# Edge sort of a graph attention kernel: the histogram over nodes by runs of 64, the lookup pass's one-hots edge by edge, and zero stores and a weight load at other places in the queue

## What was changed

The histogram counts by runs of 64 nodes: one-hots of the low 6 bits (64 columns) against one-hots of the rest (50 columns, made batch by batch in `hiH`), and two matmuls merge the 64 x 50 counts to 128 x 25. The integer digits for it come first on VectorE, and what the second pass needs (`s_f`, `b_f`, `hiA` and the like) is made after the histogram. In the second pass a batch's low one-hots are made by eight `tensor_scalar` operations in a layout [edge, node], where one `tensor_tensor` in the layout [node, edge] stood. In the DMA queue, the zero stores to `node_sums` go one after each block's table stores, and the zero rows of the query table and the load of `W1s` go behind the last block; the table stores and their readers no longer count the zero rows. The load of `xs` goes ahead of that of `t_i`. Transposes and matmuls read `loB[k][:, j, :]`. Names of unused semaphores are dropped.

```diff
+    HALF_LO, HALF_HI, HALF_SHIFT = P // 2, 2 * NB, 6
...
-        loB = [sb(f"loB{n}", [EP, P, TB], BF16) for n in range(2)]
-        lo_no = sb("lo_no", [EP, P, TB], BF16)
+        hiH = [sb(f"hiH{n}", [EP, TB, HALF_HI], BF16) for n in range(2)]
+        sel = sb("sel", [HALF_LO, P])
+        loB = [sb(f"loB{n}", [EP, TB, P], BF16) for n in range(2)]
+        lo_no = sb("lo_no", [EP, HALF_LO, TB], BF16)
+        lo_seq = sb("lo_seq", [EP, P], BF16)
...
+        def lo_inner(k):
+            return loB[k][:, 0:TB // 2, :].rearrange("p j n -> p (j n)").rearrange("p (n j) -> p n j", j=TB)
...
-            engine.wait_ge(S["kv_stored"], 48 * NB + 16)
-            engine.wait_ge(S["cleared"], 16 * (NB + 1))
+            engine.wait_ge(S["kv_stored"], 48 * NB)
+            engine.wait_ge(S["cleared"], 16 * (NB + 2))
...
-            for k in range(KD):
-                sp.dma_start(W1s[:, k, :].rearrange("p (e h) -> p e h", h=HID),
-                             W1[:, k * P:(k + 1) * P, :].rearrange("e p h -> p e h")).then_inc(S["ex_w"], 16)
...
-            sp.wait_ge(S["zwide_ready"], 1)
-            for b in range(NB + 1):
-                sp.dma_start(sums_dram[b * P:(b + 1) * P, :], zwide[:, :]).then_inc(S["cleared"], 16)
-            sp.dma_start(q_dram[NODES:NODES + P, :], zwide[:, 0:KW]).then_inc(S["kv_stored"], 16)
-
             def in_parts(rows):
                 return rows.bitcast(BF16).rearrange("n (a c) -> n a c", c=DH)
 
-            with sp.Fori(0, NB - 1) as t:
+
+            def store_block(t):
                 sp.wait_ge(S["qkp3"], t + 1)
                 sp.dma_start(kv_dram[bass.ds(t * P, P), KW:KV], kvrow[:, :]).then_inc(S["kv_stored"], 16)
                 sp.dma_start(in_parts(kv_dram[bass.ds(t * P, P), 0:KW]), qkp[:, :, DH:2 * DH]).then_inc(S["kv_stored"], 16)
                 sp.dma_start(in_parts(q_dram[bass.ds(t * P, P), :]), qkp[:, :, 0:DH]).then_inc(S["kv_stored"], 16)
+                sp.dma_start(sums_dram[bass.ds(t * P, P), :], zwide[:, :]).then_inc(S["cleared"], 16)
+
+            sp.wait_ge(S["zwide_ready"], 1)
+            with sp.Fori(0, NB - 1) as t:
+                store_block(t)
             sp.wait_ge(S["qkp3"], NB)
             sp.dma_start(kv_dram[(NB - 1) * P:N, KW:KV], kvrow[0:TAIL, :]).then_inc(S["kv_stored"], 16)
             sp.dma_start(in_parts(kv_dram[(NB - 1) * P:N, 0:KW]), qkp[0:TAIL, :, DH:2 * DH]).then_inc(S["kv_stored"], 16)
             sp.dma_start(in_parts(q_dram[(NB - 1) * P:NODES, :]), qkp[:, :, 0:DH]).then_inc(S["kv_stored"], 16)
-
+            for rows in (sums_dram[(NB - 1) * P:NODES, :], sums_dram[NODES:NODES + P, :]):
+                sp.dma_start(rows, zwide[:, :]).then_inc(S["cleared"], 16)
+            sp.dma_start(q_dram[NODES:NODES + P, :], zwide[:, 0:KW]).then_inc(S["cleared"], 16)
+            for k in range(KD):
+                sp.dma_start(W1s[:, k, :].rearrange("p (e h) -> p e h", h=HID),
+                             W1[:, k * P:(k + 1) * P, :].rearrange("e p h -> p e h")).then_inc(S["ex_w"], 16)
...
             dve.wait_ge(S["in_src"], 48)
+            digits = [loBT[n][0:EP, 0:4, 0:EC // 4].bitcast(I32) for n in range(2)]
+            quarters = s_i[:, :].rearrange("p (a b) -> p a b", a=4)
+            half_lo, half_hi = srcb[:, 0, :], srcb[:, 1, :]
+            V.tensor_scalar(digits[0], quarters, HALF_LO - 1, None, ALU.bitwise_and).then_inc(S["chain"], 1)
+            V.tensor_scalar(digits[1], quarters, HALF_SHIFT, None, ALU.logical_shift_right).then_inc(S["chain"], 1)
+            dve.wait_ge(S["chain"], 2)
+            V.tensor_copy(half_lo.rearrange("p (a b) -> p a b", a=4), digits[0]).then_inc(S["chain"], 1)
+            V.tensor_copy(half_hi.rearrange("p (a b) -> p a b", a=4), digits[1]).then_inc(S["chain"], 1)
+            dve.wait_ge(S["chain"], 4)
+            dve.wait_ge(S["lo_ready"], 2)
+
+            def count_onehots(i, k):
+                lo, hi = (h[:, bass.ds(i * TB, TB)] for h in (half_lo, half_hi))
+                V.tensor_tensor(lo_inner(k), lo_no[:, :, :], lo.unsqueeze(1).to_broadcast([EP, HALF_LO, TB]), ALU.is_equal)
+                return V.tensor_tensor(hiH[k][:, :, :], lo_seq[:, None, 0:HALF_HI].to_broadcast([EP, TB, HALF_HI]),
+                                       hi.unsqueeze(2).to_broadcast([EP, TB, HALF_HI]), ALU.is_equal)
+
+
+            def pass1(i, k):
+                ge(dve, S["hist"], i - 1)
+                count_onehots(i, k).then_inc(S["onehot"], 1)
+
+            batches(dve, pass1)
+
+
             V.tensor_copy(s_f[:, :], s_i[:, :]).then_inc(S["chain"], 1)
-
-            V.tensor_scalar(loBT[0][0:EP, 0:4, 0:EC // 4].bitcast(I32), s_i[:, :].rearrange("p (a b) -> p a b", a=4), P - 1, None,
-                            ALU.bitwise_and).then_inc(S["chain"], 1)
-            V.tensor_scalar(loBT[1][0:EP, 0:4, 0:EC // 4].bitcast(I32), s_i[:, :].rearrange("p (a b) -> p a b", a=4), SHIFT, None,
-                            ALU.logical_shift_right).then_inc(S["chain"], 1)
-            dve.wait_ge(S["chain"], 3)
-            V.tensor_copy(b_f[:, :].rearrange("p (a b) -> p a b", a=4), loBT[0][0:EP, 0:4, 0:EC // 4].bitcast(I32)).then_inc(S["chain"], 1)
-            dve.wait_ge(S["consts"], 9)
+            V.tensor_scalar(digits[0], quarters, P - 1, None, ALU.bitwise_and).then_inc(S["chain"], 1)
+            V.tensor_scalar(digits[1], quarters, SHIFT, None, ALU.logical_shift_right).then_inc(S["chain"], 1)
+            dve.wait_ge(S["chain"], 7)
+            V.tensor_copy(b_f[:, :].rearrange("p (a b) -> p a b", a=4), digits[0]).then_inc(S["chain"], 1)
+            hi_b, lo_b = same[:, :, :].rearrange("p a b -> p (a b)")[:, 0:EC], srcb[:, 0, :]
+            V.tensor_copy(hi_b.rearrange("p (a b) -> p a b", a=4), digits[1]).then_inc(S["chain"], 1)
+            dve.wait_ge(S["consts"], 11)
             V.tensor_copy(identb[:, :], ident[:, :]).then_inc(S["identb_ready"], 1)
-            hi_b, lo_b = same[:, :, :].rearrange("p a b -> p (a b)")[:, 0:EC], srcb[:, 0, :]
-            V.tensor_copy(hi_b.rearrange("p (a b) -> p a b", a=4), loBT[1][0:EP, 0:4, 0:EC // 4].bitcast(I32)).then_inc(S["chain"], 1)
-            dve.wait_ge(S["chain"], 5)
+            dve.wait_ge(S["chain"], 9)
             V.tensor_copy(lo_b, b_f[:, :]).then_inc(S["lo_ready"], 1)
             V.tensor_tensor(srcb[:, 1, :], s_f[:, :], b_f[:, :], ALU.subtract)
             for a in range(NB):
                 V.tensor_scalar(hiA[:, a, :], hi_b, float(a), None, ALU.is_equal).then_inc(S["a_ready"], 1)
-            dve.wait_ge(S["lo_ready"], 2)
-
-            def onehot(i, k):
-                first = i * TB
-                cols = lo_b[:, first:first + TB] if isinstance(i, int) else lo_b[:, bass.ds(first, TB)]
-                return V.tensor_tensor(loB[k][:, :, :], lo_no[:, :, :],
-                                       cols.unsqueeze(1).to_broadcast([EP, P, TB]), ALU.is_equal)
-
-
-            def pass1(i, k):
-                ge(dve, S["hist"], i - 1)
-                onehot(i, k).then_inc(S["onehot"], 1)
-
-            batches(dve, pass1)
-
 
             dve.wait_ge(S["hist"], NBATCH)
-            V.tensor_scalar(full_i[:, :], bank[7][:, 0:NB], float(G - 1), None, ALU.add).then_inc(S["full"], 1)
-            dve.wait_ge(S["full"], 1)
+            V.tensor_copy(cnt[1][0:HALF_LO, 0:2, :].rearrange("p a b -> p (a b)"), bank[7][0:HALF_LO, 0:HALF_HI]).then_inc(S["full"], 1)
+            dve.wait_ge(S["hist_whole"], 1)
+            V.tensor_scalar(full_i[:, :], bank[7][:, 256:256 + NB], float(G - 1), None, ALU.add).then_inc(S["full"], 1)
...
-                ge(dve, S["kv_stored"], 48 * t + 16)
+                ge(dve, S["kv_stored"], 48 * t)
...
-                onehot(i, k).then_inc(S["loB_ready"], 1)
+                for j in range(TB):
+                    ins = V.tensor_scalar(loB[k][:, j, :], lo_seq[:, :], b_f[:, bass.ds(i * TB + j, 1)], None, ALU.is_equal)
+                ins.then_inc(S["loB_ready"], 1)
...
-            pe.wait_ge(S["a_ready"], NB)
-
             def histogram(i, k):
                 pe.wait_ge(S["onehot"], i + 1)
                 for j in range(TB):
-                    mm = T.matmul(bank[7][:, 0:NB], loB[k][:, :, j],
-                                  hiA[:, :, bass.ds(i * TB + j, 1)].rearrange("p n a -> p (n a)"),
+                    mm = T.matmul(bank[7][0:HALF_LO, 0:HALF_HI], lo_inner(k)[:, :, j], hiH[k][:, j, :],
                                   start=(isinstance(i, int) and i == 0 and j == 0),
                                   stop=(isinstance(i, int) and i == NBATCH - 1 and j == TB - 1), skip_group_check=True)
                 mm.then_inc(S["hist"], 1)
 
             batches(pe, histogram)
-            pe.wait_ge(S["consts"], 9)
+            pe.wait_ge(S["consts"], 11)
+
+            pe.wait_ge(S["full"], 1)
+            runs = cnt[1][0:HALF_LO, 0:2, :].rearrange("p a b -> p (a b)")
+            T.matmul(bank[7][:, 256:256 + NB], ident[0:HALF_LO, :], runs[:, 0:HALF_HI:2], start=True, stop=False, skip_group_check=True)
```

(58 more changed lines are left out.)

## The computation

```python
def gnn(x, edge_index, edge_attr, ...):       # x: 3125 x 256, E = 50000 edges, 18 attributes, H = 16 heads, D = 8
    qkv = layernorm(x) @ Wqkv + bqkv
    q, k, v = ...                             # per node
    s, t = edge_index                         # edges come sorted by t (dst), not by s (src)
    ke = k[t] + (edge_attr @ Wk_rpe + bk_rpe)
    qe = q[s] * SCALE + (edge_attr @ Wq_rpe + bq_rpe)
    attn = segment_softmax(einsum('ehd,ehd->eh', qe, ke), s, n)
    return segment_sum(v[t] * attn[..., None], s, n)
x = x + gnn(...)
x = x + moe_ffn(layernorm(x))                 # 8 experts, top 2, hidden 512
```

## Where the time went without the edit

| what | value |
|---|---|
| time, median of 3 | 1688.1 us |
| the profiled execution's own time | 1685.55 us |
| its span | 1683.7 us |
| PE / VectorE (DVE) / ScalarE (ACT) / GpSimd (POOL) busy | 79% / 63% / 41% / 61% |
| granted TensorE clock, mean | 0.825 |
| scatter issues, L607, 392 | 401.7 us busy, mean 1025 ns |
| idle of GpSimd before them | 217.4 us, 115.6 of it "issue" |
| load of W1s, 2 x 2048 KB | 16.0 us from issue to landing |
| window 13 to 78 us: PE / DVE busy, clock, DMA share, rate | 54.36 / 35.18 us, 1.00, 1.03, 337 GB/s |
| window 94 to 600 us: PE / DVE / POOL busy, clock, DMA share | 376.59 / 323.45 / 376.12 us, 0.62, 0.13 |

### Its profile

One profiled execution on the slowest core, in us unless ns is written; L12 is line 12 of the kernel. 1 busy time (PEld: TensorE's weight loads), 2 busy tenths in 40 slices (PEclk: granted clock), 3 DMA queues, 4 the chain that ended last, 5 costly groups with the idle time before them and its releaser, 6 DMA issues.

```text
span 1683.7 us, 36706 instructions
## 1 busy us (share of the span) xinstructions
PE 1331.0 (79%) x8040; PEld 1015.8 (60%) x8041; DVE 1058.4 (63%) x3637; ACT 682.1 (41%) x2296; POOL 1025.3 (61%) x1032
## 2 busy tenths in 40 slices
PE   5838787877777756999999999999992436999996
PEld 5736666665666534677777777777771433666664
DVE  6566666666666654677687777777773652555553
ACT  4413222222222215566566666666650542222221
POOL 1057777777777777777777777777760472333332
PEclk9966655566666657999999999999996557999999
DMA  8931111111111117889988888888864432333332
GB/s 245 391 117 45 39 38 35 39 39 35 39 39 39 38 46 220 272 277 281 279 261 255 254 256 253 254 256 254 252 205 137 154 119 73 52 54 55 54 54 28
DMA packets 188961, 245.46 MB, mean 146 GB/s; under 512 B 66620, under 2 KB 155564, under 8 KB 188520
## 3 DMA queue, kind: packets, MB, share of 16 engines
q0 software_dynamic: 55024, 138.30, 29.6%
q1 hardware_dynamic: 133880, 106.60, 20.7%
HBM read 171.11 MB, written 74.72 MB: 146 GB/s over the span
## 4 chain that ended last, share of the span: by engine, by line
PE 36%; POOL 20%; issue 13%; DMA 13%; DVE 9%; SPq 5%; ACT 2%; DVEq 0%; POOLq 0%; ACTq 0%
POOL sorted_edges L607 12%; DMA kv<-kv_table,rec 7%; PE bank L1596 7%; POOL kv L622 7%; PE bank L1689 7%; PE bank L1705 6%; PE bank L1574 3%; PE bank L1571 3%; DMA sorted_edges<-recb,pos 3%; PE bank L1568 3%; SPq L432 3%; DVE same L801 2%; PE bank L1697 1%; PE bank L1555 1%; POOL routed_rows L652 1%
## 5 line engine op out<-in xcount | busy, mean ns | idle before, releaser
L622 POOL DMA_INDIRECT kv<-kv_table,rec x492 | 470.2, 956 | 155.6 <-issue 131.1
L607 POOL DMA_INDIRECT sorted_edges<-recb,pos x392 | 401.7, 1025 | 217.4 <-issue 115.6
L1596 PE MATMUL bank<-wv,ohw 128*128 128x272 f32 x984 | 249.6, 397 | 1.0 <-ACT sums L1338 1.0
L669 POOL DMA_INDIRECT out_x<-yt,dest x57 | 89.0, 1561 | 191.9 <-DVE yt L1197 137.5
L1596 PEld LDWEIGHTS bank<-wv,ohw 128*128 128x128 f32 x984 | 180.3, 193 | 34.1 <-issue 1.5
L948 DVE TENSOR_TENSOR wv<-kv,bank 128x1024 f32<-128x1024 f32 x123 | 148.8, 1210 | 0.3 <-ACT bank L1329 0.3
L1508 PEld LDWEIGHTS bank<-cnt,loBT 128*128 128x128 f32 x784 | 129.2, 258 | 9.8 <-issue 9.5
L1508 PE MATMUL bank<-cnt,loBT 128*128 128x25 f32 x784 | 133.2, 326 | 1.1 <-issue 0.9
L1568 PE MATMUL bank<-Wrpe,eaT 116*128 116x256 bf16 x492 | 97.1, 279 | 43.2 <-DMA kv<-kv_table,rec 36.9
L1689 PE MATMUL bank<-W1s,xtT 128*128 x228 | 115.7, 631 | 15.9 <-issue 9.1
L1571 PE MATMUL bank<-qw,ohT 128*128 128x256 bf16 x738 | 124.6, 278 | 0.0
(11 more groups left out here) (264 smaller groups left out, 2793.6 us busy)
## 6 DMA issues: line engine op xcount, KB each, us to landing
sorted_edges<-padrec SPq DMA_DIRECT2D x41, 360.0 KB
rec<-sorted_edges SPq DMA_DIRECT2D x123, 120.0 KB
node_sums<-sums SPq DMA_DIRECT2D x123, 119.0 KB
qw<-q_table SPq DMA_DIRECT2D x123, 96.0 KB
kv<-kv_table,rec POOLq DMA_INDIRECT x492
xt<-routed_rows SPq DMA_DIRECT2D x57, 130.0 KB, 2.1
sorted_edges<-recb,pos POOLq DMA_INDIRECT x392
W1s<-in_L_ffn_W SPq DMA_DIRECT2D x2, 2048.0 KB, 16.0
```

The source lines that it names most:

```text
L607: nc.gpsimd.indirect_dma_start(rec_dram, bass.IndirectOffsetOnAxis(pos[k][:, j:j + 1], 0), recb[k][:, j, :], None).then_inc(S[f"scat{k}"], 16)
L622: nc.gpsimd.indirect_dma_start(kv[k][:, j, :], None, kv_dram, bass.IndirectOffsetOnAxis(rec[k][:, j, F_T:F_T + 1].bitcast(I32), 0)).then_i ...
L1596: mm = T.matmul(bank[2][:, 0:AW], oh32[k][:, :], wv[k % 2][:, j, :, :].rearrange("p h d -> p (h d)"), start=(j == 0), stop=(j == G - 1))
```

## Measured

Faster: a run takes 0.8% less time than it did.

The changed kernel takes 1674.5 us (median of four, 1673.5 to 1675.3) against 1688.3 us (now four runs, 1687.3 to 1690.4): the ratio is 0.992, 95% interval 0.9907 to 0.9933, so 13.7 us less. The forecast was 29 us less. The profiled execution took 1674.91 us, its span is 1673.1 us; the spans of the two profiled executions differ by 10.6 us, so some 3 us of the medians' difference do not show in this pair of traces (the profiled execution before was 2.7 us faster than the median before). A second trace of the changed kernel, taken with the last experiment, is the last column: two traces of one kernel differ by 2 us at the start of the third batch and by 4 us at the first gather, so single microseconds of one pair are not to be trusted.

The account below looks back on a forecast made before the run. It took TensorE to bound the old histogram loop, VectorE the new one, and GpSimd the sort from the first scatter on. Terms 22 + 12 - 5 = 29 us less gave 1,659 us, range 1,649 to 1,673.

Parts of the forecast that it names:

- The wait for the zero stores goes, and GpSimd's idle time with it: Start of the sort: the 13.0 us wait disappears, where GpSimd had idled 8.9 us; part of 22 us at the start.
- The forecast's further 4 us ahead of the third batch: Start of the sort: GpSimd had idled 4 us more before the third batch, since VectorE was late; within the 22 us.
- The histogram becomes bound by VectorE, 1.9 us for two batches, and the first scatter comes 9 to 10 us earlier: Histogram loop: 1.9 us instead of 2.57, some 16 us less; first position about 12 us earlier, first scatter 9 to 10.
- the loop's addresses "in every operand": Histogram loop before: TensorE-bound, 16 matmuls in 2.24 us with loop addresses in every operand; new weights get fixed addresses.
- that floor near 80: Start of the sort: filling records the scatter also waits for land only near 80 us, limiting its gain to 9 to 10.
- Small one-hots let GpSimd in, 0.25 us a batch, 12 us: Steady sort loop: eight short operations with gaps let GpSimd in, 0.25 us in each of 46 batches, 12 us.
- the forecast's way to slower, all eight as one block: Sort: eight operations hold GpSimd as one block or twice a batch, filling ends late, about 1,700 us; slower 0.04.
- VectorE has about 2 us of slack in a batch: Steady sort loop: VectorE has about 2 us of slack in each batch.
- The late weights give 5 us back: Sort's end: the first weights, 4 MB, stand ahead of the first group's loads and give 5 us back.

Follow-up runs that it names:

- the last experiment: Changed kernel with the lookup pass's one-hots in one piece: 1675.3 us, ratio 0.9941; the changed kernel itself, run beside it: 1670.4 us, ratio 0.9919.

## Afterwards

### Why the change won 14 us and not 29

Two terms first. A scatter issue on GpSimd takes 0.97 us, and what it takes beyond that while a VectorE operation runs is called a hold. The filling is the writing of padding records to the sorted array, which the scatter waits for.

The main cause of the gain is the wait that left the start of the sort. Before, the first projected rows waited 13.0 us for the zero rows of the query table, which stood in one DMA queue behind 4 MB of weights and 26 zero stores, and GpSimd, whose scatter issues bound the sort, idled 8.9 us with them. With the queue's edits alone (zero stores and weights moved, histogram and one-hots as before) its last issue ended 12.8 us earlier and the kernel took 5.2 us less, since the same edits moved the weights to the sort's end. The shortfall is mainly twofold: the holds on GpSimd in the steady sort moved to other operations instead of going away (2 to 4 us won where 12 were forecast), and the histogram stayed bound by TensorE (the first scatter 4.1 us earlier where 9 to 10 were forecast). The late weights took 6 us back, 1 us more than forecast.

The forecast's steps one by one:

- **The wait for the zero stores goes, and GpSimd's idle time with it.** Right for the wait itself: the second batch starts 12.6 us earlier after the change, 4.1 of it inherited from the first scatter, so 8.5 where 8.9 were forecast. The forecast's further 4 us ahead of the third batch came only in part: an idle time of 3.3 us is left (it was 5.7), and the third batch gained 1.7 us more. The start gave 14.3 us (16.1 in a second trace) where 22 were forecast.
- **The histogram becomes bound by VectorE, 1.9 us for two batches, and the first scatter comes 9 to 10 us earlier.** This step failed. Its loop went from 2.57 to 2.28 us for two batches, since 16 matmuls still take 2.12 us, and the first scatter came 4.1 us earlier. The forecast blamed the loop's addresses "in every operand" for 140 ns a matmul and took weights of 64 columns at fixed addresses to be fast. Only the moving operand had the loop's address; that this was the cost fits the 16 matmuls outside the loop, which took 75 ns each, though no run changed it alone. What failed is the second half: at fixed addresses, with 64 stationary columns, a matmul still took 132 ns. With the weights padded to 128 columns and nothing else changed, the loop took 1.82 us, the first position was ready at 76 us, and the kernel took 1662.3 us, a ratio of 0.9863 to the kernel before, where the changed kernel has 0.9919. That run also bears out the other half of the step: the scatter then waits for the filling, until 78.9 us instead of 85.4, and the forecast had put that floor near 80.
- **Small one-hots let GpSimd in, 0.25 us a batch, 12 us.** This step failed in size, and it is the largest miss. The trace agrees that the eight small operations hold no issue: of 47 issues with one of them running 0.12 us after the start, 46 took at most 0.98 us. So the forecast's way to slower, all eight as one block, did not come about either. But batches 3 to 48 took only 1.7 us less (4.1 in a second trace). ScalarE starts a batch's records when the scatter two batches earlier has landed, and VectorE waits for ScalarE (19 times each from 300 to 500 us), so VectorE's work stands at a fixed phase to GpSimd's issues. Making the one-hots 0.7 us longer moved what comes behind them, and two 0.42 us subtractions of the projected block now run at the start of an issue, the second of them 0.07 to 0.11 us behind it in 22 of 25 blocks (0.79 to 0.84 us in 23 of 25 with the one-hots in one piece): 13.1 us of holds where the one-hots had made 15.8. With the one-hots back in one piece these two held no issue and the one-hots did, for 15.6 us. With the two subtractions replaced by multiplications of 0.29 us the batches fell from 10.46 and 10.57 us to 10.32 and 10.42. Beside the changed kernel on one chip, the one-hots in one piece cost 3.8 us over the sort, so 2 to 4 us is what the step was worth.
- **VectorE has about 2 us of slack in a batch.** Not contradicted: with one-hots that take 0.7 us more a batch, the issues from 130 to 590 us show no wait for a position. The 2 us themselves were not tried.
- **The late weights give 5 us back.** Right in kind, a little small. The gap from the last scatter to the first gather went from 5.9 to 12.0 us. With only the weights put back to their old place in the changed kernel it is 5.95 again, and the kernel took 1663.8 us, a ratio of 0.9875, 7.4 us less than the changed kernel.

The sum by the traces: 14.3 at the start and 1.7 in the steady sort, less 6.1 at its end, gives 9.9 us for the first gather and 10.6 for the span. The medians say 13.7. In the second trace of the changed kernel the terms are 16.1, 4.1 and 6.0, some 14 us for the first gather, so the medians lie between what the two traces give. By the ratios, the queue's edits alone give 5.2 us, the histogram on top of them some 4.7 and the edge-by-edge one-hots some 3.7; the last two are differences of runs, the middle one between two chips. The expert stage and the attention run as before: from the first gather to the end it is 1049.2 us before and 1048.5 after, and 1046.3 to 1052.4 over all traces.

The Trainium skill, in "SBUF — State Buffer", section "Who interferes with whom", says that VectorE and GpSimd share one pair of SBUF ports as an exclusive lock, held for the whole instruction, and that one-operand operations in a two-port mode take it as well as operations with two SBUF inputs (the latter against a GpSimd operation that reads SBUF). By that rule the one-operand multiplications can hold an issue until they end, and in 37 of 41 cases they did (0.29 us long, excess 0.12 and 0.25 us). The traces differ from it on who waits: it gives the pair to whichever starts first, and an issue that starts 0.09 us before the VectorE operation is still held. The eight one-hot operations, with one operand and in SBUF as well, held none of 47 issues for more than 0.06 us, and no run here shows what sets them apart.

### What to carry to other kernels

In this kernel a collision of two engines at a fixed phase wasn't removed by cutting up the operation that collides: list what comes behind it on that engine and where it will land, before counting the hold as won. Count a matmul with under 128 stationary columns from a row with such a load, not from the column count. And when a large load is moved out of a busy stretch, look at what stands behind it in its new place: here 4 MB slowed the landing of the last scatter and of the first loads, and at its old place it cost nothing once the wait behind it was gone (first scatter at 85.26 us with it there and without).

### What the runs showed of the hardware

- 16 bf16 matmuls with 64 stationary columns take 2.12 us; with 128 columns, the same 50 moving columns and fixed addresses, 1.52 us and then bound by VectorE, at a granted clock of 1.00 in both. A weight load is recorded with 217 ns and with 168 ns (medians).
- 16 bf16 matmuls with 128 stationary and 25 moving columns took 1.20 us at fixed addresses and 2.24 us in a loop that puts its address into the moving operand, at a granted clock of 1.00; that the address is the cause is argued, not tested.
- Some VectorE operations that run 0.12 us after the start of a scatter issue hold it until they end: the 0.68 us one-hots cost 0.35 us on average (45 issues), the 0.42 us subtractions that start 0.09 us behind it 0.39 us, 0.29 us multiplications in their place 0.25 us, and the 3.35 us comparison of slots nearly 3 us. Comparisons that read one operand from the bank cost nothing (70 issues), and eight bf16 operations 0.17 us apart nothing that shows (46 of 47 issues).
- Eight `tensor_scalar` operations on VectorE of 128 bf16 elements a partition take 1.39 us, one every 0.17 us, as much as the same operation on 392 elements a partition (4.35 us for 25).
- With 4 MB in flight, the last scatter landed after 5.8 us instead of 2.2, and the first gather came 6 us later than without.
